# A decoder layer on one core: the attention and FFN phase put in another order

**Profile.** The page is one execution under the profiler, slowest core; times in us unless marked ns, Lnnn a source line. Parts: engine busy times, 40 slices in busy tenths (PEclk is TensorE's granted clock), DMA queues, the critical chain, the costliest instruction groups (busy, mean ns, idle before and its releaser), DMA issues. The chain is left out here.

```text
span 3495.7 us, 48928 instructions
## 1 busy us (share of the span) xinstructions
PE 2900.8 (83%) x18996; PEld 1292.6 (37%) x18996; DVE 2765.5 (79%) x3063; ACT 2036.6 (58%) x3638; POOL 1841.8 (53%) x950
## 2 busy tenths in 40 slices
PE   5888889889888898898888857888888887888888
PEld 2222222222222222222222324555555555555565
DVE  3999999999999999999998726655666666666665
ACT  4776676677767766777675423444444444444454
POOL 3788978978879889798799631111111111111100
PEclk8999999999999999999998977999999999899999
DMA  4112111111121111111215261111000000000000
GB/s 141 49 46 64 46 58 46 34 58 52 46 64 46 58 46 34 58 43 55 75 44 167 85 196 32 38 38 38 26 21 25 20 20 20 20 20 20 21 7 13
DMA packets 120534, 173.55 MB, mean 50 GB/s; under 512 B 13297, under 2 KB 48753, under 8 KB 119794
## 3 DMA queue, kind: packets, MB, share of 16 engines
q1 hardware_dynamic: 120306, 170.42, 15.2%
HBM read 101.18 MB, written 67.11 MB: 48 GB/s over the span
## 5 line engine op out<-in xcount | busy, mean ns | idle before, releaser
L811 POOL TENSOR_TENSOR h<-h,c_rep 128x1024 f32<-128x1024 f32 x512 | 1198.6, 2354 | 279.7 <-ACT carry L584 278.9
L744 DVE TENSOR_TENSOR_SCAN h<-r_ps,carry,h 128x512 f32<-128x512 f32 x768 | 947.2, 1284 | 12.6 <-ACT r_ps L578 12.2
L578 ACT ACTIVATE r_ps<-r_ps,decay 128x512 f32<-128x512 f32 x1024 | 631.2, 656 | 358.1 <-PE r_ps L334 357.5
L731 DVE TENSOR_TENSOR h<-u_ps,b_rep 128x1024 f32<-128x1024 f32 x512 | 624.3, 1219 | 61.3 <-PE u_ps L345 60.4
L345 PE MATMUL u_ps<-dtu,spread 32*128 32x512 f16 x2048 | 319.7, 391 | 103.0 <-DVE h L731 102.4
L334 PE MATMUL r_ps<-dt,spread 32*128 32x512 f16 x2048 | 315.3, 387 | 56.8 <-DVE h L744 44.2
L1709 POOL TENSOR_TENSOR x<-x,rows 128x1024 f32<-128x1024 f32 x16 | 40.2, 2511 | 572.5 <-PE sps L1096 572.5
L357 PE MATMUL y_ps<-h,gather 128*32 128x512 f32 x2048 | 287.3, 629 | 55.4 <-POOL h L811 55.4
L744 DVE TENSOR_TENSOR_SCAN h<-r_ps,zero,h 128x512 f32<-128x512 f32 x256 | 315.0, 1278 | 6.9 <-ACT r_ps L578 6.7
L40 PE MATMUL nat<-region,act 128*128 128x512 f16 x512 | 213.4, 417 | 85.4 <-DVE act L1529 85.4
L40 PE MATMUL fps<-x,region 128*128 128x256 f16 x1024 | 279.7, 273 | 2.4 <-issue 2.4
(11 more groups left out here) (234 smaller groups left out, 5882.2 us busy)
## 6 DMA issues: line engine op xcount, KB each, us to landing
u_t_dram<-u SPq DMA_DIRECT2D x16, 1024.0 KB, 4.9
z_t_dram<-zs SPq DMA_DIRECT2D x32, 512.0 KB, 3.0
uz<-u_t_dram SPq DMA_DIRECT2D x64, 256.0 KB, 3.9
uz<-z_t_dram SPq DMA_DIRECT2D x64, 256.0 KB, 4.2
y_t_dram<-y SPq DMA_DIRECT2D x64, 256.0 KB, 2.4
region<-y_t_dram SPq DMA_DIRECT2D x32, 256.0 KB, 3.6
x<-dram_x SPq DMA_DIRECT2D x16, 512.0 KB, 3.7
o_in<-o_dram SPq DMA_DIRECT2D x16, 512.0 KB, 4.6
```

What stands on the lines that cost most here:

```text
L578: nc.scalar.activation(bank, bank, ACT.Exp, scale=decay[:, col:col + 1]).then_inc(s_da, 1)
L731: nc.vector.tensor_tensor(h[:, g % H_GROUPS, o:o + 2, :], u_ps[:, :, :], b_rep[:, c % 2:c % 2 + 1, :].broadcast_to([P, 2, TS]), ALU.mult). ...
L744: nc.vector.tensor_tensor_scan(row, r_ps[:, 2 * (pair % 2) + o, :], row, start, ALU.mult, ALU.add)\
L811: nc.gpsimd.tensor_tensor(rows, rows, c_rep[:, c % 2:c % 2 + 1, :].broadcast_to([P, 2, TS]), ALU.mult)\
```

**Timings so far.**

| what | us |
|---|---|
| median of the timed runs | 3502.72 |
| the profiled execution's own time | 3497.45 |
| its span | 3495.7 |
| PE busy | 2900.8 (83%) |
| DVE busy | 2765.5 (79%) |
| ACT busy | 2036.6 (58%) |
| POOL busy | 1841.8 (53%) |

**Reference program.**

```python
x = layernorm(x + mamba(x))            # xz = x@W_in; dt, B, C; scan over 16 states; (y*silu(z))@W_out + b_out
qh, kh, vh = split(x@wq.T+bq), split(ctx@wk.T+bk), split(ctx@wv.T+bv)       # 16 heads of 32
probs = softmax(where(mask == 0, -1e9, qh@kh.T/sqrt(32)))
x = layernorm(x + (probs@vh)@wo.T + bo)
hidden = x@W1 + b1
imag = w_im * sin(theta + 0.1*hidden)
act = relu(hidden + (cos(theta)*w_re + sin(theta)*w_im) * imag * 0.1)
x = layernorm(x + act@W2 + b2)
```

**Change tried.** Keys and values leave the scan phase and are made at the start of the second, where `body(0)` becomes a function of its own, `first()`: the rows of chunk 0 are loaded and summed in the scan phase (two adds on GpSimd), six tiles of y have two buffers and are projected into `nat` rather than `sps`, between the steps of the softmax. In all other bodies the scores are moved to behind w1's units 0 to 3, the masking and maxima with them, both exps are in a row behind `relu(b, 2)`, the statistics and norm of the next chunk's x1 come ahead of the masking rather than between the two `probabilities`, the first `probs_out` stands ahead of `relu(b, 5)`, and GpSimd no longer waits for the scores ahead of `x2_bias`. The last two bodies are one. Cut to its core (`...` marks what is left out):

```diff
@@ scan phase @@
+                    sp.dma_start(x_t[:, 0, :], a["b_out"].broadcast_to([P, D])).then_inc(s_first, 16)
+                    sp.dma_start(a["x0"], a["x"]...[:, 0:2, :]).then_inc(s_first, 16)
+                if s == 62:
+                    sp.wait_ge(s_yl, 2 * OUT_TILES)
+                    ... loads of wk_t and wv_t
-                if s in KV_AT:
-                    keys_values(KV_AT.index(s))          # on PE and on ACT
+                nc.scalar.activation(a["o0"][:, i, :] if i < 2 else zs[:, i % 2, :], pj[:, :], ACT.Copy, ...)
+                if s == 60:
+                    nc.gpsimd.tensor_tensor(a["x0"], a["x0"], a["o0"], ALU.add).then_inc(s_fb, 1)
+                if s == 61:
+                    nc.gpsimd.tensor_tensor(a["x0"], a["x0"], x_t[:, 0:1, :]..., ALU.add)
@@ second phase, PE @@
+            def first():
+                keys(0)
+                x1_transposed(0, 0)
+                values(0)
+                queries(0)
+                scores(0, 0, 0, (0, 1), ())
+                scores(0, 0, 0, (2, 3), ())
+                scores(0, 1, 0, (0, 1), ())
+                keys(1)
+                scores(0, 1, 0, (2, 3), ())
+                values(1)
+                out_projection(0, 0, nat)
+                out_projection(0, 1, nat)
+                probs_t(0, 0, (0, 1, 2, 3))
+                attend(0, 0, 0)
+                out_projection(0, 2, nat)
+                probs_t(0, 1, (0, 1, 2, 3))
+                attend(0, 1, 0)
+                out_projection(0, 3, nat)
+                attention_out(0)
+                out_projection(0, 4, nat)
+                out_projection(0, 5, nat)
             def body(...):
                 hidden(b, 0)
                 ... out projections, if any
-                hidden(b, 1)
                 scores(c, 0, batch, (0, 1), ops)
-                hidden(b, 2)
+                hidden(b, 1)
                 scores(c, 0, batch, (2, 3), ops)
-                hidden(b, 3)
-                second(b, 0)
+                hidden(b, 2)
                 scores(c, 1, batch, (0, 1), ops)
-                hidden(b, 4)
-                second(b, 1)
+                hidden(b, 3)
                 scores(c, 1, batch, (2, 3), ops)
+                second(b, 0)
+                hidden(b, 4)
+                second(b, 1)
                 hidden(b, 5)
@@ ACT, body @@
                 relu(b, 2)
+                exps(c, 0)
+                exps(c, 1)
                 sine(b, 3)
                 hid_out(b, 4)
                 relu(b, 3)
                 sine(b, 4)
-                exps(c, 0)
                 hid_out(b, 5)
                 relu(b, 4)
-                exps(c, 1)
-                deviation("x1", 0, c + 2)        # now ahead of hid_out(b, 0)
                 sine(b, 5)
                 hid_out(b, 6)
+                probs_out(c, 0, (0, 1))
                 relu(b, 5)
                 sine(b, 6)
-                probs_out(c, 0, (0, 1))
@@ DVE, body @@
+                statistics("x1", 0, c + 1, x1[:, 1 - par, :, :])
                 mask(c)
                 normalize("w2", 2, d, x2[:, par, :, :])
+                normalize("x1", 0, c + 1, x1[:, 1 - par, :, :])
                 masked(c, 0, (0, 1))
+                fraction(b, 0)
+                masked(c, 0, (2, 3))
                 fraction(b, 1)
                 mix(b, 0)
-                masked(c, 0, (2, 3))
+                masked(c, 1, (0, 1))
+                row_maximum(c, 0)
                 fraction(b, 2)
                 act_low(b, 0)
                 mix(b, 1)
-                row_maximum(c, 0)
-                masked(c, 1, (0, 1))
+                masked(c, 1, (2, 3))
+                less_maximum(c, 0)
                 act_low(b, 1)
                 fraction(b, 3)
                 mix(b, 2)
-                masked(c, 1, (2, 3))
-                less_maximum(c, 0)
-                act_low(b, 2)
-                mix(b, 3)
                 row_maximum(c, 1)
-                fraction(b, 4)
-                act_low(b, 3)
+                act_low(b, 2)
                 less_maximum(c, 1)
-                mix(b, 4)
+                mix(b, 3)
+                fraction(b, 4)
+                act_low(b, 3)
                 probabilities(c, 0)
-                act_low(b, 4)
-                fraction(b, 5)
-                statistics("x1", 0, c + 1, ...)
+                mix(b, 4)
                 probabilities(c, 1)
-                normalize("x1", 0, c + 1, ...)
+                act_low(b, 4)
+                fraction(b, 5)
                 mix(b, 5)
```

More of the change, by code:

```diff
@@ L53 @@
 PIECES = NJ * 3 + 3
-KV_AT = (60, 61, 62, 63)
 OUT_TILES = 16
@@ L303, in last_chunk @@
                         load_y_tile(i)
-                    if s == min(OUT_AT + 2 + 2 * i, 63):
+                    if i >= 2 and s == min(OUT_AT + 2 + 2 * i, 63):
                         store_out_tile(i)
+                if s == 62:
+                    sp.wait_ge(s_yl, 2 * OUT_TILES)
+                    for n, name in enumerate(("wk_t", "wv_t")):
+                        sp.dma_start(w_out_raw[:, KD * n:KD * n + KD, :], a[name].rearrange("(k p) n -> p k n", p=P))\
+                            .then_inc(a["s_kv_loaded"], 16)
             for c in range(NC):
@@ L1035, in load_y @@
             def load_y(i):
[L1036 to L1052, removed]
+                load(y_first[i % 2] if i < OPS_FIRST * NT else y_t[:, :, :], a["y_t"].rearrange("(j p) t -> p j t", p=P)
+                     [:, :, EARLY_OUT * TC + i * P:EARLY_OUT * TC + (i + 1) * P], s_yt[i % 2])
@@ L1056, in load_piece @@
                 load(pieces[n][0], pieces[n][1], s_stage[(n - 2) % 4])
-            def body(c, par, batch, front, back, late, ops, more):
+            def first():
+                load_mask(0, 0)
+                for dst, name in ((b_q, "b_q"), (b_1, "b_1"), (theta, "theta"), (w_re, "w_re"), (w_im, "w_im")):
+                    load(dst[:, :], a[name], s_small)
+                load_y(0)
+                load_y(1)
+                for n, name in enumerate(("b_out", "b_o", "b_2")):
+                    load(rows[:, n, :], a[name].broadcast_to([P, D]), s_rows)
+                for s in range(2):
+                    load(w_out[:, s, :, :], a["w_in_rows"][:, :, 2 * D + s * D:2 * D + s * D + D], s_wout)
+                load_next(0, 0)
+                for n in range(2, 6):
+                    load_piece(n)
+                for i in range(OPS_FIRST * NT):
+                    sp.wait_ge(s_yl, i + 1)
+                    if i + 2 <= OPS_FIRST * NT:
+                        load_y(i + 2)
+                    if i + 6 < len(pieces):
+                        load_piece(i + 6)
+                    store_projection(i)
@@ L1059, in body @@
+            def body(c, par, batch, front, late, ops, more):
                 if more:
-                    if back:
-                        sp.wait_ge(s_rwo, c * NT)
+                    sp.wait_ge(s_rwo, c * NT)
                     load(x1[:, 1 - par, :, :], chunk_rows("x", c + 1), s_xin)
@@ L1064, in body @@
                         sp.wait_ge(s_ost, 16 * NT * (CHUNKS - EARLY_OUT))
-                    sp.wait_ge(s_x1, c + 1)
+                    sp.wait_ge(s_x1, c)
                     load(o_in[:, :, :], chunk_rows("o", c + 1), s_oin)
-                if front and back:
+                if front:
                     sp.wait_ge(s_cap, c * 2)
@@ L1075, in body @@
                         i = m * NT + t
-                        if not (isinstance(i, int) and i == (CHUNKS - EARLY_OUT) * NT - 1):
+                        if i < (CHUNKS - EARLY_OUT) * NT - 1:
                             sp.wait_ge(s_yl, i + 1)
                             load_y(i + 1)
[L1079 to L1086, removed]
+                        store_projection(i)
+                if not front:
+                    sp.wait_ge(s_x["w2"], c * NT)
+                    load(chunk_rows("out", c - 1), x2[:, 1 - par, :, :], s_out)
+            all_chunks(sp, first, body)
             sp.wait_ge(s_out, CHUNKS * 16)
@@ L1103, in natural, with x1_transposed @@
                 return last
-            def x1_transposed(c, par, back):
+            def x1_transposed(c, par):
                 pe.wait_ge(s_x["x1"], (c + 1) * NT)
-                if back:
+                if not (isinstance(c, int) and c == 0):
                     pe.wait_ge(s_rwo, c * NT)
@@ L1123, in queries, with out_projection, keys, values @@
                     last.then_inc(s_qp, 1)
-            def out_projection(c, m, t):
-                i = m * NT + t
+            def out_projection(c, i, into):
+                t = i % NT
                 pe.wait_ge(s_yl, i + 1)
-                pe.wait_ge(s_q, (c + 1) * KD)
-                pe.wait_ge(s_oe, i - 1) if not (isinstance(i, int) and i < 2) else pe.wait_ge(s_wout, 32)
-                natural(sps[:, t, :], y16, w_out, NJ, t, 0, NJ).then_inc(s_op, 1)
+                if i == 0:
+                    pe.wait_ge(s_wout, 32)
+                if into is sps:
```

(225 more changed lines are left out.)

372 lines of the change are left out of this document (172 added, 200 removed).

**Effect.** Run time went down by 4.7%.

The changed kernel takes 3336.06 us (median) against 3502.47 us for the kernel before, a ratio of 0.9525 (95% interval 0.9506 to 0.9544): 166 us less. One of the four timed runs of the kernel before took 4486.67 us and the other three 3501.79 to 3502.72, so it moves their median by under 0.3 us. The profiled executions have spans of 3331.4 and 3495.7 us, so 164.3 us have to be found.

The account below looks back on a forecast made before the run. PE was taken as the second phase's busiest engine, not full, standing still in two long waits caused by the order of work. 3503 - 105 (fifteen chunks) - 40 (first chunk) = 3358 us, range 3295 to 3435.

Parts of the forecast that it names:

- early scores free PE of its wait for the activations: Second phase: all four score groups ahead of `second(b, 0)` give PE work during its wait, 46.8 us over eight chunks.
- The wait for the evacuated probabilities: Second phase: PE's wait, 47.4 us over eight chunks, shrinks as `relu(b, 5)` and x1 work leave `probs_out`'s path; part stays.
- 7 us a chunk: Second phase: gain per chunk out of 11.8 us that PE waits for evacuated probabilities and the activations' first low half.
- Fifteen equal chunks: Second phase after the first chunk: each of fifteen chunks gains the same 7 us, 105 us in all.
- The first chunk, 40 us forecast: Start of second phase, 134 us long: loads and sums move to the scan phase, projections beside the softmax; net gain 40 us.
- The forecast's way to the slower side: Second phase: VectorE's masking waits for scores, delaying activations; 3 us lost a chunk, 3533 us in all; slower given 0.03.

**Why the prediction was right in its sum and wrong in its cause.**

The forecast was 3358 us, in 3295 to 3435; the kernel takes 3336.06 us. The forecast took 105 us off for fifteen chunks at 7 us each and 40 for the first chunk. A chunk is measured here from one set of x2 transposes to the next; bodies 1 to 5 also project the scan's y, bodies 6 to 15 do not. By luck the sum came out near: ten chunks gained 111.5 us where 70 were forecast, five gained 17.5 where 35 were, and the first part 35.3 of 40. The cause that was given for the largest term was not the one.

- **The step that failed: early scores free PE of its wait for the activations.** The prediction read PE's 5.8 us wait a chunk as an order of work, `second(b, 0)` standing ahead of half of the scores. The main cause of the measured outcome is another part of the same diff: GpSimd no longer waits for the scores (`pool.wait_ge(s_scp, ...)` ahead of `x2_bias`) before it adds its biases. The prediction gave that line no term. The wait had put three GpSimd adds of 2.4 to 2.7 us beside three VectorE instructions in a row, the last of which makes the first unit's low half, for which PE waits. They took 1.95, 2.71 and 2.82 us in place of 0.42, 0.69 and 0.68: 5.7 us a chunk. With that single wait taken out of the kernel before, and nothing else of the change, it takes 3390.06 us, a ratio of 0.9684 (0.9668 to 0.9700), 110 us less, where the whole change gives 166; PE's wait for the activations falls from 5.8 to 0.2 us a chunk. In the ten chunks without a projection it makes 74 of the 111.5 us. With the scores back in their old places and all else kept, the changed kernel takes 3342.23 us, 6 us more than with them early, and that wait stays at 0.2 us.
- **What the early scores are worth depends on GpSimd.** While its adds stand in the wrong place, early scores hide 31 us of the damage in the ten chunks without a projection (827.4 to 796.1 us). Once the adds are moved, early scores are worth 0.3 us (753.3 to 753.0): PE no longer waits 1.7 us a chunk for VectorE's probabilities, but its wait for the evacuated ones grows from 6.8 to 8.8. With the x1 work and the first evacuation out of the way as well, they are worth 10 us (725.9 to 715.9).
- **The wait for the evacuated probabilities** was forecast to shrink because x1's statistics and norm, and the first evacuation, leave its path. It did: 6.8 us a chunk before, 4.3 after, and 8.8 with those parts of the change put back, x1's standard deviation on ScalarE among them. They are worth 37 us in the ten chunks with early scores (753.0 to 715.9) and 27 with late ones (753.3 to 725.9). Which of them counts for more was not tried apart.
- **"7 us a chunk" was too small for the plain chunks.** They went from 83.6 to 71.7 us, 11.9. The forecast took 7 of the 11.8 us that it read in two waits. That reading was low: its 47.4 us for the evacuated probabilities were seven waits and not eight, so 6.8 us a chunk and 12.6 for both, and a third wait of 1.7 us, for VectorE's probabilities, was left out. PE's waits fell from 14.3 to 4.9 us a chunk, 9.4. The rest is PE itself: in the ten chunks it was busy for 666.3 us where it was 690.8 with the same matmuls, and the granted clock over the stretch rose from 0.91 to 0.96. Just after the wait for the activations in the kernel before, a stop of 5.7 us, the granted clock was 0.50, 1.2 GHz, for the next 4.9 us, in which matmuls of 512 columns started 0.43 us apart. Then it was 1.00, 2.4 GHz, at which the same ones start 0.22 us apart elsewhere in the chunk. With GpSimd's wait alone taken out PE was busy for 668.8 us, so 22 of these 24.5 us went with that one stop. Here a wait removed gave back more than its own length.
- **Fifteen equal chunks was wrong for five.** Bodies 1 to 5 gained 17.5 us together, 3.5 each. There the load of the second of a chunk's two y tiles stood in SyncE's queue behind the wait for the last norm of chunk c-2, and that norm came later on VectorE and ScalarE than before: the load went out 11.8 us after the x2 transposes where it had gone out at 7.2. PE waited about 6 us a chunk for y's low half, made from that tile, where it had waited 1.6. With the load issued ahead of that wait the kernel takes 3298.57 us (0.9429, 0.9414 to 0.9445), and the five bodies 423.3 us and not 459.9. With GpSimd's wait alone taken out of the kernel before, they had gained 38 us (439.2), so the rest of the change cost them 21 of these.
- **The first chunk, 40 us forecast without a sum:** up to the first x2 transposes of the second phase (2136.7 and 2101.4 us) the profiled executions differ by 35.3 us. From the end of the last GpSimd multiply of the scan phase (1994.9 and 1991.0 us) it is 141.8 us before and 110.4 after, 31.4 us; the other 3.9 lie in the scan phase, whose end varied between 1989.5 and 2000.7 us among the profiled runs. With the old order in all other bodies and only this part kept, the kernel takes 3478.40 us, 19 us less than before, as bodies 1 to 5 took 14 us longer there. What the early loads, the two buffers and the place of the projections are each worth was not tried apart.
- **The forecast's way to the slower side,** VectorE's masking held up by late scores, did not show: VectorE's own wait for scores fell from 8.2 to 0.8 us a chunk, and PE's wait for masked scores is 0.3. It shows only with GpSimd's old wait put back beside early scores, where PE waits 2.8 us a chunk for the masking, since VectorE's long instructions then stand ahead of it.

The trace ahead of the change held the cause. Its row of PE's waits named VectorE's `act_low`; the step left out was to ask why that instruction came late: its longest was 2825 ns against a median of 684.

The Trainium skill, "SBUF — State Buffer", section "Who interferes with whom", says of the ports that DVE (VectorE) and GpSimd share that "it's an exclusive lock", that a DVE instruction with two SBUF inputs contends with a GpSimd instruction that reads SBUF, and that one in a 2-port perf mode, which `tensor_scalar` can enter, does too, where the other "**fully blocks**". The traces agree: two of the three long instructions have two tensor inputs in SBUF, the third is a `tensor_scalar` (in which mode it ran no run shows), and each ended 0.3 to 0.6 us after a GpSimd add ended. In the masking just ahead, whose first input is in PSUM, two instructions took 0.86 us together although a GpSimd add began 0.09 us after the first, and they take 0.86 us where GpSimd is idle too.

**What to carry to other kernels.**

When PE waits for another engine's instruction, look at that instruction's own shortest, median and longest time before the order of work is blamed: equal work with one long case a chunk points to contention, and what runs on GpSimd in those microseconds is the first suspect. In this kernel the adds of an engine off the path cost nothing on PE where VectorE was masking from PSUM or had slack; a wait that only placed them cost 110 us, and taking it out alone was a one-line experiment. When a reordering moves a late step, check what stands behind it in a DMA queue.

**What was not expected of the hardware.**

GpSimd and VectorE did not slow each other in proportion. With three GpSimd adds back to back, three VectorE instructions of 0.4 to 0.7 us each came to 2.0 to 2.8 us, one ending after each add, while the adds went only from 2.35 to 2.4 to 2.7 us. The contention also moves with the adds: with the one wait removed from the kernel before, the adds meet two small mask instructions, of which the second took ten times its time,

```profile
2888.85 2.39 DVE L1536 TENSOR_SCALAR cap<-cap 128x154 f32<-128x154 f32 x1
```

against this in the kernel before:

```profile
2954.06 0.24 DVE L1536 TENSOR_SCALAR cap<-cap 128x154 f32<-128x154 f32 x1
```

There nothing on PE waited for it: its wait for the activations was 0.2 us a chunk. So VectorE's busy time in bodies 6 to 15 fell only from 542.6 to 515.2 us, 27 and not the 57 that 5.7 us a chunk would make, while the ten chunks became 74 us shorter.
